# Projecting two of four chunks at the end of each cross attention, two in the phase behind it

**Profiler page.** How to read it: one execution, slowest core, us unless ns; L and a number is a source line. 1 busy time by engine, 2 the same in 40 slices (tenths; PEclk the granted TensorE clock), 3 DMA queues, 4 the chain that set the end, 5 groups by cost and what they waited for, 6 DMA issues and landing times. The chain is left out here.

```text
span 2268.5 us, 29856 instructions
## 1 busy us (share of the span) xinstructions
PE 2065.7 (91%) x10498; PEld 1116.0 (49%) x10498; DVE 1327.0 (58%) x2575; ACT 996.1 (44%) x1666; POOL 1372.6 (61%) x753
## 2 busy tenths in 40 slices
PE   7899999999888889999999978689899989989886
PEld 5344444445337634444444533455555555555544
DVE  4576666666387457666666623555546464655543
ACT  2444544445453244454444531354444545444441
POOL 3189999999710118999999972663534546354421
PEclk8999999999999999999999998799999999999998
DMA  5000000000110000000000004310102112010102
GB/s 159 10 1 10 11 10 6 10 11 11 43 64 28 1 0 1 10 10 10 6 10 11 10 26 172 102 38 19 38 18 65 36 56 60 28 37 18 38 1 74
DMA packets 57963, 72.09 MB, mean 32 GB/s; under 512 B 22003, under 2 KB 32808, under 8 KB 57320
## 3 DMA queue, kind: packets, MB, share of 16 engines
q1 hardware_dynamic: 52492, 67.70, 9.7%
q10 hardware_dynamic: 5340, 2.69, 0.4%
HBM read 40.88 MB, written 12.58 MB: 24 GB/s over the span
## 5 line engine op out<-in xcount | busy, mean ns | idle before, releaser
L698 POOL TENSOR_TENSOR att_psum_p<-att_probs,att_psum_p 128x1024 f32<-128x1024 f32 (+1 forms) x342 | 811.6, 2373 | 59.8 <-ACT att_probs L760 16.3
L813 DVE TENSOR_REDUCE att_mx<-att_ring 128x1 f32<-128x400 f32 (+1 forms) x1024 | 522.3, 568 | 258.1 <-PE att_ring L901 256.0
L760 ACT ACTIVATE att_probs<-att_st 128x1024 f32<-128x1024 f32 (+1 forms) x416 | 416.8, 1023 | 329.1 <-PE att_st L924 238.4
L944 PE MATMUL att_av<-att_probs,att_v 128*64 128x512 f32 (+1 forms) x1664 | 399.4, 604 | 0.0
L1993 POOL TENSOR_TENSOR l_raw<-l_raw,l_rden 128x512 f32<-128x512 f32 x128 | 132.9, 1039 | 254.6 <-DVE l_rden L1951 254.5
L901 PE MATMUL att_ring<-att_k_hi,att_q_hi 64*128 64x400 f32 (+1 forms) x1024 | 268.7, 406 | 11.3 <-DVE att_kd L796 5.6
L901 PEld LDWEIGHTS att_ring<-att_k_hi,att_q_hi 64*128 64x128 f32 x1024 | 145.4, 184 | 184.2 <-DVE att_mx L813 108.2
L924 PE MATMUL att_st<-att_q_hi,att_kd_hi 64*128 64x512 f32 (+1 forms) x832 | 198.4, 425 | 2.2 <-ACT att_v L752 1.4
L944 PEld LDWEIGHTS att_av<-att_probs,att_v 128*64 128x64 f32 (+1 forms) x1664 | 102.5, 136 | 191.7 <-issue 166.4
L1840 ACT ACTIVATE l_raw<-l_raw,l_low 128x256 f32<-128x256 f32 x256 | 127.8, 500 | 124.1 <-DVE l_low L1943 123.2
L924 PE MATMUL att_st<-att_q_lo,att_kd_hi 64*128 64x512 f32 (+1 forms) x832 | 181.3, 392 | 0.0
(11 more groups left out here) (247 smaller groups left out, 3409.5 us busy)
## 6 DMA issues: line engine op xcount, KB each, us to landing
l_t_sin<-l_raw SPq DMA_DIRECT2D x256, 64.0 KB, 2.0
o_scratch<-att_o_sb SPq DMA_DIRECT2D x32, 256.0 KB, 2.4
all_table<-in_c_rotary_dram SPq DMA_DIRECT2D x8, 1024.0 KB, 5.6
out_o<-o_scratch SPq DMA_DIRECT2D x4, 1024.0 KB, 8.3
mid_o<-o_scratch SPq DMA_DIRECT2D x3, 1024.0 KB, 10.2
all_wqkv<-in_L_ffn_wqkv_dram SPq DMA_DIRECT2D x2, 1536.0 KB, 9.3
l_w<-in_L_ffn_w_dram SPq DMA_DIRECT2D x2, 1364.0 KB, 6.8
load_xin<-in_x_dram SPq DMA_DIRECT2D x4, 512.0 KB, 7.6
```

The costliest lines, as they stand in the source:

```text
L698: pool.tensor_tensor(psum_p[0:rows, g % 2, :, :], probs[0:rows, n % PBUFS, :, :], a[0:rows], ALU.add).then_inc(summed, 1)
L760: act.activation(probs[0:rows, n % PBUFS, :, :], st[0:rows, n % 2, :, :], ACT.Exp, scale=DH ** -0.5).then_inc(exped, 1)
L813: dve.reduce_max(mx[:, g % 2, 4 * h + u, t:t + 1], ring[:, (r + h) % RINGS, 0:MCOLS[t][1]], AX.X).then_inc(ring_read, 1)
L944: last = pe.matmul(av[halves[h], :], v[0:rows, kt, cols], probs[0:rows, n % PBUFS, h, :], start=kt == 0, stop=kt == KT - 1)
```

**Starting point.**

| what | value |
|---|---|
| time, median of 3 runs | 2275.8 us (2272.8 to 2276.61) |
| profiled execution, its own time | 2270.28 us |
| its span in the profile | 2268.5 us |
| TensorE matmul busy | 2065.7 us, 91% |
| GpSimd busy | 1372.6 us, 61% |
| VectorE busy | 1327.0 us, 58% |
| ScalarE busy | 996.1 us, 44% |
| mean granted TensorE clock | 0.971 |
| VectorE busy from 620.6 to 665.0 us (44.4 us, in the mid phase) | 34.75 us |
| TensorE busy from 1410 to 1425 us, granted clock there | 3.78 us, 0.51 |

**Reference program.**

```python
def xattn(x, context):                        # 8 heads of 64
    q, k, v = heads(x @ Wq), heads(context @ Wk), heads(context @ Wv)
    attn = softmax(q @ k.T * 64 ** -0.5)
    return heads_joined(attn @ v) @ Wo + bo   # 512 -> 256

x = x + xattn0(layernorm(x), ctx)
x = x + butterfly_ffn(layernorm(x))           # 256 -> 1024 -> gelu -> 256
x = x + xattn1(layernorm(x), ctx)
x = x + gated_layers(layernorm(x))            # two layers of local attention and gated feed-forward
```

**Patch.** Each attention is given the output weights, the bias and the places for two chunks' rows. After its last division it projects chunks 0 and 1 into the four banks of `st` and adds them to the residual stream. `mid_phase` and `output_phase` project chunks 2 and 3, with PSUM banks of their own for each product, and their norms stand in a new order. Besides, the wait of TensorE for the constants of the attention stands at the first score instead of at the start, and in `butterfly_ffn_phase` the reciprocal of a chunk's norm stands between the two adds instead of behind them. The bias of the first attention is loaded by the attention into `b_out`, not by the load phase.

```diff
@@ attention_order
-    return out + [("sums", g, 0, 0)] + [("invert", g, i, 0) for i in range(4)] + [("divide", g, 0, 0)]
+    out += [("sums", g, 0, 0)] + [("invert", g, i, 0) for i in range(4)] + [("divide", g, 0, 0)]
+    return out + [("out", c, m, 0) for c in range(TAIL) for m in range(DT)]
@@ attention_phase, sync
+            sp.dma_start(out.w, out.w_src.rearrange("(k p) d -> p k d", p=P)).then_inc(w_in, 16)
+            sp.dma_start(out.bias, out.bias_src.rearrange("(k p) -> p k", p=P), allow_slow_non_contiguous=True).then_inc(w_in, 16)
...
-                    if ahead and g == LAST_PAIR + 1:
-                        sp.wait_ge(o_stored[LAST_PAIR % 2], 16 * (LAST_PAIR // 2 + 1))
+                    if p == PAIRS - 1 and 1 <= c <= TAIL:
+                        if c == TAIL:
+                            sp.wait_ge(cast, units[(PAIRS - 1, 4 + NCH - 1, 0)] + 1)
+                        sp.wait_ge(o_stored[(g - 1) % 2], 16 * ((g - 1) // 2 + 1))
                         for k in range(PAIRS):
-                            sp.dma_start(first_rows[k], o_dram[k * P:(k + 1) * P, 0:CH]).then_inc(ahead_in, 16)
+                            sp.dma_start(out.rows[c - 1][k], o_dram[k * P:(k + 1) * P, (c - 1) * CH:c * CH]).then_inc(rows_in[c - 1], 16)
@@ attention_phase, vector
+                if kind == "out":
+                    n = DT * p + u
+                    dve.wait_ge(made, n + 1)
+                    part = resid[:, u, p * CH:(p + 1) * CH]
+                    dve.scalar_tensor_tensor(part, st[:, p, u, :], out.bias[:, u:u + 1], part, ALU.add, ALU.add).then_inc(added, 1)
@@ attention_phase, tensor
-            pe.wait_ge(consts_set, 2)
...
+                if kind == "out":
+                    if p == 0 and u == 0:
+                        pe.wait_ge(w_in, 32)
+                        pe.wait_ge(exped, STEPS)
+                    if u == 0:
+                        pe.wait_ge(rows_in[p], 16 * PAIRS)
+                    for k in range(PAIRS):
+                        last = pe.matmul(st[:, p, u, :], out.w[:, k, u * P:(u + 1) * P], out.rows[p][k], start=k == 0, stop=k == PAIRS - 1)
+                    last.then_inc(made, 1)
...
+                        if n == 0:
+                            pe.wait_ge(consts_set, 2)
@@ output_phase, tensor
-            per_chunk = DT * PAIRS
-            for c in range(NCH + 1):
-                for i in range(per_chunk):
-                    if c < NCH:
-                        out.product(pe, c * per_chunk + i)
-                    if c and i == PAIRS:
-                        norm.mean(pe, c - 1)
-                if c:
-                    norm.variance(pe, c - 1)
+            norm.mean(pe, 0)
+            norm.mean(pe, 1)
+            norm.variance(pe, 0)
+            norm.variance(pe, 1)
+            out.product(pe, 2, 0)
+            out.product(pe, 2, 1)
+            out.product(pe, 3, 0)
+            norm.mean(pe, 2)
+            out.product(pe, 3, 1)
+            norm.variance(pe, 2)
+            norm.mean(pe, 3)
+            norm.variance(pe, 3)
@@ output_phase, vector
+            norm.centre(dve, 0)
+            norm.centre(dve, 1)
+            norm.invert(dve, 0)
+            norm.invert(dve, 1)
+            out.add(dve, 2, 0)
+            out.add(dve, 2, 1)
+            norm.centre(dve, 2)
+            out.add(dve, 3, 0)
+            out.add(dve, 3, 1)
+            norm.centre(dve, 3)
+            norm.invert(dve, 2)
+            norm.invert(dve, 3)
             constants.convert_sel(dve)
@@ mid_phase, tensor
-            out_product(0, 0)
-            out_product(0, 1)
-            out_product(1, 0)
             norm.mean(pe, 0)
-            out_product(1, 1)
-            out_product(2, 0)
             norm.variance(pe, 0)
             norm.mean(pe, 1)
+            out_product(2, 0)
             out_product(2, 1)
-            turn_up()
             norm.variance(pe, 1)
             norm.mean(pe, 2)
             out_product(3, 0)
             out_product(3, 1)
             norm.variance(pe, 2)
+            turn_up()
             norm.mean(pe, 3)
             norm.variance(pe, 3)
@@ mid_phase, vector (after)
+            norm.centre(dve, 0)
             combine(7, 0)
+            norm.invert(dve, 0)
+            combine(8, 0, range(4))
+            norm.centre(dve, 1)
+            combine(8, 0, range(4, HT0))
+            add(2)
+            combine(9, 0, range(4))
+            norm.centre(dve, 2)
+            combine(9, 0, range(4, HT0))
+            add(3)
+            norm.invert(dve, 1)
             combine(9, 1, range(4))
+            norm.invert(dve, 2)
             combine(9, 1, range(4, HT0))
             norm.centre(dve, 3)
+            combine(8, 1)
             norm.invert(dve, 3)
+            combine(7, 1)
@@ butterfly_ffn_phase, vector
                 if c:
-                    for m in range(DT):
-                        add(DT * (c - 1) + m)
+                    add(DT * (c - 1))
                 if c >= 2:
                     norm.invert(dve, c - 2)
+                if c:
+                    add(DT * (c - 1) + 1)
```

More of the change, by code:

```diff
@@ L109, in mean @@
     def mean(self, pe, c):
-        if self.source_ready:
+        if self.source_ready and self.source_ready[1](c) > 0:
             sem, count = self.source_ready
@@ L206, in __init__ @@
         self.upb = s.sb("upb", [P, HT0])
-        self.o_bias = s.sb("o_bias", [P, DT])
 def load_phase(nc, a, ident, ones_mean, ones64, eps, resid, ctx_t, hn, fold, *weights):
@@ L277, in _ @@
                              **slow).then_inc(kept_in, 16)
-            sp.dma_start(fold.o_bias[:, :], a["L0_xattn_bo"].rearrange("(k p) -> p k", p=P), **slow).then_inc(kept_in, 16)
             sp.dma_start(fold.upb[:, :], a["L0_ffn_up_bias"].rearrange("(t p) -> p t", p=P), **slow).then_inc(kept_in, 16)
@@ L281, in _ @@
                 sp.dma_start(fold.biases[:, :, i], a[n].rearrange("(t p) -> p t", p=P), **slow).then_inc(kept_in, 16)
-            sp.wait_ge(kept_in, 16 * 6)
+            sp.wait_ge(kept_in, 16 * 5)
         @block.gpsimd
@@ L477, with __init__ @@
 NORM_AT[9] = [("scale", 0, 0, 0)]
-LAST_PAIR = CHUNKS - NCH
+TAIL = 2
+class Tail:
+    def __init__(self, w, w_src, bias, bias_src, rows):
+        self.w, self.w_src, self.bias, self.bias_src, self.rows = w, w_src, bias, bias_src, rows
 def attention_order():
@@ L572, in attention_order, with attention_phase @@
     g = CHUNKS - 1
-    return out + [("sums", g, 0, 0)] + [("invert", g, i, 0) for i in range(4)] + [("divide", g, 0, 0)]
-def attention_phase(nc, tag, resid, hn, ctx_t, w, wv, o_dram, ident, ones_mean, ones64, eps, ahead=None):
+    out += [("sums", g, 0, 0)] + [("invert", g, i, 0) for i in range(4)] + [("divide", g, 0, 0)]
+    return out + [("out", c, m, 0) for c in range(TAIL) for m in range(DT)]
+def attention_phase(nc, tag, resid, hn, ctx_t, w, wv, o_dram, ident, ones_mean, ones64, eps, out):
     with Scope(nc, tag) as s:
@@ L607, in attention_phase @@
         o_stored = [s.sem(f"o_stored{i}") for i in range(2)]
-        ahead_in = s.sem("ahead_in")
+        w_in, made, added = s.sem("w_in"), s.sem("made"), s.sem("added")
+        rows_in = [s.sem(f"rows_in{c}") for c in range(TAIL)]
         mean_done, centred, squared, var_done = s.sem("mean_done"), s.sem("centred"), s.sem("squared"), s.sem("var_done")
@@ L653, in _ @@
         def _(sp):
-            if ahead:
-                out_w, out_w_src, first_rows = ahead
-                sp.dma_start(out_w, out_w_src.rearrange("(k p) d -> p k d", p=P)).then_inc(ahead_in, 16)
+            sp.dma_start(out.w, out.w_src.rearrange("(k p) d -> p k d", p=P)).then_inc(w_in, 16)
+            sp.dma_start(out.bias, out.bias_src.rearrange("(k p) -> p k", p=P), allow_slow_non_contiguous=True).then_inc(w_in, 16)
             for op in order:
@@ L659, in _ @@
                 if kind == "turn":
+                    if g == 0:
+                        sp.wait_ge(consts_set, 2)
                     sp.wait_ge(ring_read, reads_at[op])
@@ L667, in _ @@
                     sp.dma_start(o_dram[p * P:(p + 1) * P, c * CH:(c + 1) * CH], o_sb[:, g % 2, :]).then_inc(o_stored[g % 2], 16)
-                    if ahead and g == LAST_PAIR + 1:
-                        sp.wait_ge(o_stored[LAST_PAIR % 2], 16 * (LAST_PAIR // 2 + 1))
+                    if p == PAIRS - 1 and 1 <= c <= TAIL:
+                        if c == TAIL:
+                            sp.wait_ge(cast, units[(PAIRS - 1, 4 + NCH - 1, 0)] + 1)
+                        sp.wait_ge(o_stored[(g - 1) % 2], 16 * ((g - 1) // 2 + 1))
                         for k in range(PAIRS):
-                            sp.dma_start(first_rows[k], o_dram[k * P:(k + 1) * P, 0:CH]).then_inc(ahead_in, 16)
-            if ahead:
-                sp.wait_ge(ahead_in, 16 * (PAIRS + 1))
+                            sp.dma_start(out.rows[c - 1][k], o_dram[k * P:(k + 1) * P, (c - 1) * CH:c * CH]).then_inc(rows_in[c - 1], 16)
             for i in range(2):
@@ L967, with __init__ @@
 class Output:
```

(116 more changed lines are left out.)

**Predicted.** TensorE's standstill at both attention ends was to take projections, with VectorE's fold and norm work ending the mid phase and alternating projections and norms the output phase; 4 + 15 + 4.5 + 2 = 25.5 us gave 2250 us, between 2242 and 2262.

**Effect.** Run time went down by 0.76%.

The kernel took 2257.8 us (median of 4 runs, 2256.85 to 2260.02), and the kernel before, on the same chip, 2276.2 us (4 runs, 2272.8 to 2279.27). The ratio is 0.9924, with a 95% interval of 0.9911 to 0.9938: faster by 14 to 20 us.

A forecast was written before the change was run, and what follows sets the result against it.

The forecast's parts named there:

- the four terms of the sum: Whole kernel: mid phase 4 us, output phase 15, first feed-forward 4.5, attention waits 2, together 25.5 us saved.
- the wrong term: Mid phase: expected to end about 4 us earlier, with the attention's 7 us included.
- the two that were low: Last output phase, ending some 15 us earlier with 7 us counted, and first feed-forward, gaining about 4.5 us.
- Each attention ends some 7 us later, for 14 us of projection: Attention ends: two chunks' projection, 7.03 us each, fill TensorE's standstills of 8.94 and 15.57 us.
- The output phase ends 15 us earlier with those 7 us counted: Last output phase: two norms run during loads, two projections are left, chunk 3 is centred before the reciprocals; 15 us.
- The reciprocal ahead of the feed-forward's last add gives 4.5 us: First feed-forward's end: the scale at 791.27 us waits on the last reciprocal and holds the next phase; about 4.5 us.
- The waits for the attention's constants give 1 us each: Second attention's first matmul no longer waits for the memset of the ones; 1 us per attention, 2 in all.
- The mid phase ends 4 us earlier, the 7 us included: Mid phase: VectorE's fold and norm work stays, two adds leave, norm chunks spread differently; ends about 4 us earlier.
- the two adds of the forecast: Mid phase: the only VectorE work said to leave, while its fold and norm work stays.
- the norm chunks spread differently: Mid phase: given, with two adds leaving, as grounds for ending about 4 us earlier, the 7 us included.
- The strongest way to slower: Later phases: VectorE, loads and lowered TensorE clock fill the room; both 7 us stay against 6.5 gained; about 2283 us.

**Why the prediction was right on the whole, and where it was wrong.**

The kernel was predicted at 2250 us, between 2242 and 2262, and took 2257.8 us. The direction and the range held; one of the four terms of the sum was wrong. That the range held owes something to its width: the wrong term missed by 13 us, and the two that were low gave back 3.5 us.

The main cause of the gain is the second attention's end: projections of two chunks moved out of the output phase into time in which TensorE had stood still. The output phase went from 65.05 to 42.20 us, the attention from 563.23 to 568.50 us. With those projections put back behind the second attention, in a new order of the norms, the output phase took 63.37 us and the kernel 2272.6 us, at a ratio of 0.9997 to the kernel before.

- **Each attention ends some 7 us later, for 14 us of projection: right.** From the last sum of an attention to the next phase it took 9.9 us in the kernel before, and with the change 16.7 us in the first and 16.8 us in the second.
- **The output phase ends 15 us earlier with those 7 us counted: right, a little low.** 22.9 us less in the phase, 5.3 us more in the attention, so 17.6 us. Within the phase TensorE's busy time fell from 46.2 to 29.8 us, and the other 6.5 us were idle time of TensorE: the load of the rows, ahead of which it had stood, now passes under the norms of the first two chunks.
- **The reciprocal ahead of the feed-forward's last add gives 4.5 us: right.** The phase lost 5.4 us, and got 5.65 us back when the adds alone were put first again.
- **The waits for the attention's constants give 1 us each: right at the start, not shown at the end.** TensorE's first matmul came 0.03 us after the start of the second attention, where the kernel before had 1.1 us. At the end of the first attention nothing of it is to be seen (7.1 us longer, where the projections alone were to make it 7); the second got 5.3 us longer, but an attention differs by up to 4 us from profile to profile.
- **The mid phase ends 4 us earlier, the 7 us included: wrong, and this is the step that failed.** The phase was to lose 11 us and got 2.0 us longer, 62.30 to 64.33 us, so the half of the change at the first attention is a loss. With that half alone undone the kernel took 2248.0 us, against 2257.8 us with it; by their ratios to the kernel before, 0.9891 and 0.9924, that is some 7.5 us.

The reading that VectorE's work bounds the mid phase was right; taking from it that the phase would shrink was the error. VectorE was busy 47.8 us in the phase before and 48.2 us after, though it had four adds fewer (the two adds of the forecast are four instructions, 2.8 us), and TensorE, which was relieved, only 39.7 of 64.3 us. A phase 11 us shorter would have needed VectorE's idle time in it to fall from 14.5 to about 6 us; the forecast put this down to "the norm chunks spread differently" and worked it out from no row. The idle time rose to 16.2 us.

Two things were found that keep the phase long. A group of four folds takes 1.57 us alone and 3.66 us while GpSimd scales a chunk, and in the new order all four scales fall on folds: with the scales held back until the folds were done, the last fold ended 6.3 us sooner. Three of the scales met folds before the change too, so only 2.9 us of this are new (all folds together 24.9 us before, 27.8 us after). And the last chunk's norm is queued late, so that VectorE waited 4.4 us for ScalarE, which was held by that norm: with it moved early the wait was 0.6 us and the phase 61.35 us. These two were found in separate kernels; both together were not tried. They make about 6 of the 13 us; the rest is idle time of VectorE that the forecast counted on, and what would have removed it stays open.

On the first, the Trainium skill, page "SBUF — State Buffer", section "Who interferes with whom", says that a VectorE instruction with two inputs in SBUF contends with a GpSimd instruction that reads SBUF, and that the order of issue decides which of the two waits. The trace agrees with the contention: the fold reads two tensors in SBUF, and 3.66 - 1.57 = 2.1 us of one group is close to the length of the scale beside it, 2.42 us.

The strongest way to slower, that neither later phase gives anything back, came true for the first attention and not for the second.

**What to carry to other kernels.**

Work moved into an engine's idle time at the end of a phase lengthens that phase by what overhangs (here about 7 us of 14), so the next phase must have been bound by that work to pay for it: the output phase waited for TensorE and gave 23 us, the mid phase waited for VectorE and gave none. Before such a move, look in the next phase at the engine that stays, with its collisions as the trace has them: the same fold is 0.4 us alone and four of them are 2 us longer beside a GpSimd scale. Count what such collisions cost before the change as well: only what the new order adds is a cost of the change. Of two alike halves of a change, time each alone.

**What the runs showed of the hardware that was not expected.**

TensorE's granted clock at the start of the second attention was low after each long gap, and after a short gap it was not always the same. After 7.32 us of idle time the first four records took 3.75 us (granted clock 0.88 in the first 20 us), and after 8.43 us in the kernel before 3.76 us: the lower level of 1.2 GHz. After 1.97 to 1.98 us of idle time they took 1.96 us in the profile of after (clock 1.00, 2.4 GHz), and 2.40, 2.62, 3.55 and 3.60 us in four other kernels: there the clock fell a little later or at once, with the same gap. What decides it was not tried. It is worth up to 1.8 us at such a start, more than the 1.1 us of the wait that the change took away there.
